# Twenty-two more unread products in TensorE's waits, ahead of the second states and around the gated output and norm of chunk 0

## The chip, the cores and the metric

The kernel runs on all 8 cores of one Trainium2 chip; each core takes 16 of the 128 batch rows, with 32 steps of 128 features each, and the cores exchange nothing. The metric is the device time in microseconds of the slowest core, as the median of several runs.

## The reference, cut to what matters

Two blocks follow each other, each a residual pair of an attention part and a feed-forward part. The part that matters here is the second block's mixing layer. It solves one small linear system per batch row, step and head, and its 16 heads have 8 entries each. Then come a gate, a norm, an output product, a generated linear layer and a mixture of 8 experts, of which a token uses 2.

```python
h_kk = fexp * h_kk + einsum(bkt, kt);  h_kv = fexp * h_kv + einsum(bkt, vt)   # states
qs = cg_solve(h_kk + diag_lamb, qt);   ot = einsum('bhi,bhij->bhj', qs, h_kv) # solve, sum
og = o * sigmoid(x @ gate_w1 @ gate_w2)
og = og * rsqrt(mean(og * og) + eps);  x3 = x2 + (og * norm_weight) @ Wo      # gated output, norm
z  = x3 @ weight(mu) + bias                                                   # generated weights
xn = z * rsqrt(mean(z * z) + eps) * norm_scale                                # norm ahead of the experts
y  = sum over top-2 experts e of  w_e * (u * silu(gate)) @ W_down[e];  out = x3 + y + z
```

## The kernel before, in words

Each core's 512 tokens are two chunks of 256 (`c` is 0 or 1), and both go through the same steps, shifted against each other so that one chunk's work on VectorE lies beside the other's on TensorE. Every engine has its own program, written out by hand as a list of steps; an engine runs its list strictly in that order, and a step waits on semaphores for what it needs. So the order in `then` of TensorE's program, which the diff touches, is the order in which TensorE works.

The steps around the change, in TensorE's order, with the lines that a profile row carries:

- `m_forgets(1, n)` (line 1115): two products of 512 columns that sum the logarithms of the decays of chunk 1; between them `m_gate(1)` (line 975).
- `m_states(1, piece)` (line 1138): 8 heads each, one 128-column product a head, the states of chunk 1. The first needs `U` from VectorE (line 1916). ScalarE copies each piece out.
- `m_summed(0)` (line 1150): 8 products that add up the outputs of chunk 0, whose system VectorE has solved meanwhile. VectorE then gates (2050) and norms (2056 to 2076) them.
- `s_ogT(0)` (line 987), `s_x3T(0)` (1174, 1176), `s_t(0)` (1183, 1187), `s_z(0)` (975, 1193): the transpose, output product, generated layer, and z of chunk 0, each with a copy by ScalarE ahead of the next. VectorE sums the squares of z (line 2082), GpSimd takes the root, ScalarE scales.
- `s_znT(0)` (987) and `s_r1(0)` (1203): the transpose of the normed z and the logits of the router.
- `units.to(k)` emits units up to number k. A unit is half of an expert's hidden layer: `unit_up` (941, 942) is two products of 256 columns, ScalarE takes the silu, VectorE multiplies (line 1672, `p_hid`), and `unit_down` (957) is two products of 128 columns. The down product of unit u - 2 is emitted behind the up of unit u, and an up waits for the multiplication of the unit three before it. Units 36 to 51 are chunk 0's second mixture, units 52 to 67 chunk 1's.
- `m_summed(1)` (1150), `s_early(1)` (1161, 1162: two early terms), `s_ogT(1)` (987) and so on: the same for chunk 1.

VectorE, from its line 2076 on, runs the elimination and the substitution of chunk 1's systems, and the steps of chunk 0 (2082, 2094, 2107) and the units' multiplications stand at fixed places between.

An instruction of TensorE in the profile is half of a product in float32: every product is two instructions. The unread products, of which the kernel has seven already, come from this helper:

```python
def keep_clock(count):
    pe.wait_ge(*m_act[0].done(f"kept{PIECES[0] - 1}"))
    for _ in range(count):
        nc.tensor.matmul(ps[C:P, 6, CH:2 * CH], ident[:, 0:C], w_dn[:, 0, :, :].rearrange("p i d -> p (i d)")[:, 0:CH],
                         start=True, stop=True)
```

They write 64 partitions by 256 columns of bank 6 that nothing reads (line 982). Their wait is for the last copy of chunk 0's states, which is long past at every place of the change.

Of the kernel before, what the change touches and what calls it, by code (L numbers as in the profile page):

```python
# [706 lines left out]
def mixing_phase(nc, ctx, dram, ps, w, loaded, loaded_early, late, arena, x1, attention, out):  # L707
# [161 lines left out]
    def tile_(ap, n):  # L869
        return ap[:, n * P:(n + 1) * P]  # L870
# [16 lines left out]
    def pieces(c, piece):  # L887

        heads = PIECE_HEADS[c]
        n, first = piece * heads // H1, piece * heads % H1  # L890
        return n, first, heads, STATES[c][piece % 2]
# [25 lines left out]
    def tensor(pe):  # L917
# [54 lines left out]
        def by_tile(bank, lhsT, rhs, **kw):  # L972

            for n in tiles:
                last = nc.tensor.matmul(tile_(bank, n), tile_(lhsT, n), rhs, start=True, stop=True)
            return last
# [8 lines that stand above are left out]
        def turned(bank, x):  # L985
            for n in tiles:
                last = nc.tensor.transpose(tile_(bank, n), tile_(x, n), ident[:])
            return last
# [38 lines left out]
        def f_x1T(c):  # L1027

            pe.wait_ge(*attention["x1"].done("x1", (c + 1) * NC - 1))
            if c == 0:  # L1030

                pe.wait_ge(*su_act.done("dk"))
            turned(F_BANK[c], of_tokens(c)).then_inc(f_pe[c]("x1T"), 1)

        def f_y(c):
            pe.wait_ge(*f_dve[c].done("xm"))
            nc.tensor.matmul(F_BANK[c], w2c[:], xm, start=True, stop=True).then_inc(f_pe[c]("y"), 1)

        def f_r0(c):
            if c == 0:  # L1040
                pe.wait_ge(loaded, LOADED)
            pe.wait_ge(*f_dve[c].done("yT"))
            for n in tiles:
                last = nc.tensor.matmul(F_BANK[c][:, n * EXPERTS:(n + 1) * EXPERTS], tile_(yT[c], n), w_r0[:], start=True, stop=True)
            last.then_inc(f_pe[c]("r0"), 1)

        def k_x2T(c):


            pe.wait_ge(acc, END[c] // 2)  # L1050
            turned(M_BANK[c][0], acc0[c]).then_inc(k_pe[c]("x2T"), 1)

        def k_kx(c):
            pe.wait_ge(*k_dve[c].done("xk"))
            if c == 0:
                pe.wait_ge(*su_act.done("uw1"))
            by_tile(M_BANK[c][1], xk[c], kwT[:]).then_inc(k_pe[c]("kx"), 1)
# [48 lines left out]
        def m_forgets(c, n):  # L1106

            pe.wait_ge(*m_pool[c].done(f"fm{n}"))
            if n == 0:

                pe.wait_ge(*g_dve[c].done("fb0"))
            else:

                pe.wait_ge(*m_act[c].done("gate"))
            nc.tensor.matmul(FA_BANKS[c][n], same_batch[:], fm[:, n].rearrange("p h n -> p (h n)"), start=True,
                             stop=True).then_inc(m_pe[c](f"fa{n}"), 1)

        def m_states(c, piece):

            n, first, heads, state = pieces(c, piece)  # L1120
            if first == 0:
                pe.wait_ge(*m_act[c].done(f"db{n}"))
                pe.wait_ge(*m_dve[c].done(f"U{n}"))
            if piece >= 2:

                pe.wait_ge(*m_act[c].done(f"kept{piece - 2}"))
            elif c == 0:

                pe.wait_ge(*(g_dve[c].done("span0") if piece else m_act[c].done("q")))
            elif piece == 0:  # L1130

                pe.wait_ge(*m_act[c].done("k"))
            else:

                pe.wait_ge(*m_act[c].done("v"))
                pe.wait_ge(*g_dve[c].done("span0"))
            for h in range(heads):
                last = nc.tensor.matmul(state[:, h, :], blocks[:, n, first + h].rearrange("p b n -> p (b n)"), U_[:, n, :, first + h],  # L1138
                                        start=True, stop=True)
            last.then_inc(m_pe[c](f"st{piece}"), 1)  # L1140
# [12 lines left out]
        def s_early(c):  # L1153

            pe.wait_ge(*m_act[0].done(f"kept{PIECES[0] - 1}"))
            pe.wait_ge(*k_act[c].done("x2T"))
            pe.wait_ge(*su_dve.done("ub"))
            if c:
                pe.wait_ge(*s_dve[c - 1].done("raw"))
                pe.wait_ge(*s_act[c - 1].done("t"))  # L1160
            nc.tensor.matmul(S_BANK[1], ident[:], x2T[c], start=True, stop=False, skip_group_check=True)
            nc.tensor.matmul(T_BANK, Ub[:], to_tokens[:, c * CH:(c + 1) * CH], start=True, stop=False, skip_group_check=True)

        def s_ogT(c):
            pe.wait_ge(*m_dve[c].done("ogn"))
            if c:
                pe.wait_ge(*s_act[c - 1].done("res"))
            turned(S_BANK[0], o1[c]).then_inc(s_pe[c]("ogT"), 1)

        def s_x3T(c):  # L1170

            pe.wait_ge(*s_act[c].done("ogT"))
            pe.wait_ge(*su_dve.done("wo"))
            nc.tensor.matmul(S_BANK[1], wo1[:], ogT[c], start=False, stop=True, skip_group_check=True).then_inc(s_pe[c]("x3T"), 1)
            for n in tiles:
                nc.tensor.matmul(tile_(S_BANK[0], n), tile_(ogT[c], n), wo1[:], start=(n == 0), stop=False, skip_group_check=True)
# [12 lines left out]
        def s_z(c):  # L1189
            pe.wait_ge(*s_act[c].done("t"))  # L1190
            by_tile(S_BANK[1], tK[c], vmat[:]).then_inc(s_pe[c]("z"), 1)
            for n in tiles:
                last = nc.tensor.matmul(tile_(S_BANK[0], n), tile_(tK[c], n), vmat[:], start=False, stop=True, skip_group_check=True)
            last.then_inc(s_pe[c]("base"), 1)

        def s_znT(c):
            pe.wait_ge(*s_act[c].done("zn"))
            turned(S_BANK[1], zn[c]).then_inc(s_pe[c]("znT"), 1)
# [31 lines left out]
        def then():  # L1230
            units.to(11)
            f_x1T(1)
            units.to(12)
            f_y(1)
            units.to(14)
            f_r0(1)
            units.to(18)
            generated_weights()
            units.flush(0)
            units.to(20)  # L1240
            k_x2T(0)
            units.to(21)
            k_kx(0)
            units.to(24)
            k_scores(0, 0)
            k_scores(0, 1)
            units.to(36)
            k_mix(0, 0, 0)
            units.flush(1)
            k_mix(0, 0, 1)  # L1250
            k_mix(0, 1, 0)
            k_mix(0, 1, 1)
            k_x2T(1)
            k_y(0)
            k_kx(1)
            m_project(0)
            k_scores(1, 0)
            k_scores(1, 1)
            m_gate_rank(0)
            m_forgets(0, 0)  # L1260
            m_gate(0)
            m_forgets(0, 1)
            m_states(0, 0)
            m_states(0, 1)
            m_states(0, 2)
            m_states(0, 3)
            m_states(0, 4)
            m_states(0, 5)
            m_states(0, 6)
            m_states(0, 7)  # L1270
            k_mix(1, 0, 0)
            k_mix(1, 0, 1)
            k_mix(1, 1, 0)
            k_mix(1, 1, 1)
            k_y(1)
            m_project(1)
            m_gate_rank(1)
            s_early(0)
            m_forgets(1, 0)
            m_gate(1)  # L1280
            m_forgets(1, 1)
            m_states(1, 0)
            m_states(1, 1)
            m_states(1, 2)
            m_summed(0)
            m_states(1, 3)
            s_ogT(0)
            s_x3T(0)
            s_t(0)
            s_z(0)  # L1290
            s_znT(0)
            s_r1(0)
            units.to(48)
            m_summed(1)
            units.to(51)
            s_early(1)
            keep_clock(3)
            s_ogT(1)
            keep_clock(1)
            s_x3T(1)  # L1300
            keep_clock(2)
            s_t(1)
            keep_clock(1)
            s_z(1)
            units.to(52)
            s_znT(1)
            units.flush(2)
            units.to(53)
            s_r1(1)
            units.to(68)  # L1310
            units.flush(3)
# [1229 lines left out]
```

## Time and profile before

| | |
|---|---|
| median of 3 runs | 310.93 us (310.78 to 311.02) |
| the profiled execution | 311.03 us |
| its span, slowest core (core 4) | 309.4 us |
| spans of cores 0 to 7 | 309.3, 309.0, 309.2, 307.4, 309.4, 306.7, 309.2, 309.4 us |
| mean granted clock of TensorE, cores 0 to 7 | 0.937, 0.947, 0.937, 0.925, 0.947, 0.926, 0.947, 0.932 |
| busy on core 4: TensorE, VectorE, ScalarE, GpSimd | 262.2, 200.5, 125.4, 56.7 us |

The span is the time from a core's first to its last instruction; 1.6 us of the profiled execution lie around the slowest one. Times inside a trace count from the start of that core's span. A granted clock of 1.00 is 2.4 GHz, one of 0.50 is 1.2 GHz, and a slice with a value between them saw a change. A row "x48" merges 48 instructions, and a number in square brackets is the idle time of the engine ahead of the row, with what ended it. Ends of TensorE's instructions are modelled, so starts are the safer times.

### The profile page before, as it was taken

The page shows a single profiled execution, that of the slowest core. Times are in us where ns is not written, and L with a number is a line of the kernel's source. Part 1 is how long each engine was busy: PE and PEld are TensorE (multiplying, and loading weights), DVE is VectorE, ACT ScalarE, POOL GpSimd, SP SyncE. Part 2 cuts the span into 40 slices and gives each one's busy share as a digit, 9 for nine tenths or more (in the row PEclk, how much of TensorE's full clock was granted, in tenths as well). Part 3 has the DMA queues.
Part 4 walks back from the last instruction along what each step waited for, and adds up shares of the span by engine and source line. Part 5 has one row for each costly group of instructions (what it writes and reads, how often), then busy time and mean ns, then how long its engine had stood idle before and what let it go on. Part 6 is the DMA issues. An engine that isn't in the chain of part 4 may idle for free.

```text
span 309.4 us, 5668 instructions; the slowest of 8 cores (306.7 to 309.4 us)
## 1 busy us (share of the span) xinstructions
PE 262.2 (85%) x1759; PEld 215.5 (70%) x1759; DVE 200.5 (65%) x437; ACT 125.4 (41%) x266; POOL 56.7 (18%) x66
## 2 busy tenths in 40 slices
PE   5988579898899999998984997838966897998994
PEld 5844345656788978997981997518955686867893
DVE  1439589896773534658478689999566998513431
ACT  2001333434654565676045830325222343315643
POOL 4103332313021131114220000300001012002122
PEclk9999799999999999999998699785985599999999
DMA  6999920000000002100000000000000000000000
GB/s 129 325 334 307 336 94 2 0 4 2 2 1 2 0 3 46 21 0 0 2 1 1 2 0 2 0 1 0 2 0 1 0 0 4 0 0 19 0 3 18
DMA packets 7242, 12.89 MB, mean 42 GB/s; under 512 B 4023, under 2 KB 6173, under 8 KB 6445
## 3 DMA queue, kind: packets, MB, share of 16 engines
q1 hardware_dynamic: 7213, 12.53, 13.6%
q8 instruction: 15, 0.25, 0.3%
q14 instruction: 14, 0.11, 0.1%
HBM read 12.02 MB, written 0.51 MB: 40 GB/s over the span
## 4 chain that ended last, share of the span: by engine, by line
PE 53%; DVE 22%; issue 13%; ACT 6%; POOL 3%; DVEq 1%; DMA 1%; ACTq 0%; POOLq 0%
PE ps L1138 8%; PE ps L941 7%; PE ps L957 7%; PE ps L942 7%; PE ps L258 3%; PE ps L218 2%; DVE shared L473 2%; PE ps L1150 2%; PE ps L1076 2%; DVE shared L548 2%; DVE shared L467 2%; POOL shared L444 2%; ACT shared L1325 1%; PE ps L326 1%; PE ps L1067 1%
## 5 line engine op out<-in xcount | busy, mean ns | idle before, releaser
L1672 DVE TENSOR_TENSOR p_hid<-p_sil,ps 128x256 f32<-128x256 f32 x68 | 27.9, 417 | 32.5 <-ACT p_sil L1325 32.2
L1325 ACT ACTIVATE p_sil<-ps 128x256 f32<-128x256 f32 x68 | 25.5, 385 | 37.0 <-PE ps L942 33.0
L1138 PE MATMUL ps<-shared,w_w 128*128 128x128 f32 x128 | 28.8, 398 | 9.5 <-DVE shared L1916 6.2
L1138 PEld LDWEIGHTS ps<-shared,w_w 128*128 128x128 f32 x128 | 26.8, 248 | 12.2 <-issue 11.3
L258 PE MATMUL ps<-shared 128*128 128x512 f32 x48 | 24.8, 648 | 2.1 <-ACT shared L399 1.3
L957 PEld LDWEIGHTS ps<-w_w,p_hid 128*128 128x128 f32 x144 | 20.9, 191 | 4.9 <-issue 3.4
L1325 ACT ACTIVATE p_scaled<-ps,p_cw 128x128 f32<-128x128 f32 x68 | 21.2, 367 | 6.8 <-PE ps L957 2.4
L957 PE MATMUL ps<-w_w,p_hid 128*128 128x128 f32 x144 | 21.9, 277 | 1.4 <-DVE p_hid L1672 1.4
L1325 ACT ACTIVATE shared<-ps 128x256 f32<-128x256 f32 (+4 forms) x28 | 12.6, 478 | 24.7 <-PE ps L1138 7.7
L941 PE MATMUL ps<-p_yT,w_w 128*128 128x256 f32 x72 | 21.8, 385 | 0.0
L957 PEld LDWEIGHTS ps<-w_w_dn,p_hid 128*128 128x128 f32 x128 | 18.4, 191 | 4.8 <-issue 3.5
L942 PE MATMUL ps<-p_yT,w_w 128*128 128x256 f32 x72 | 21.4, 379 | 0.0
L957 PE MATMUL ps<-w_w_dn,p_hid 128*128 128x128 f32 x128 | 19.6, 278 | 1.6 <-DVE p_hid L1672 1.5
L941 PE MATMUL ps<-p_xnT,w_w_up 128*128 128x256 f32 x64 | 20.9, 410 | 0.0
L1606 POOL TENSOR_TENSOR p_res<-p_res,p_scaled 128x256 f32<-128x256 f32 x16 | 11.9, 746 | 47.3 <-ACT p_scaled L1325 47.1
L942 PE MATMUL ps<-p_xnT,w_w_up 128*128 128x256 f32 x64 | 20.2, 399 | 0.0
L1606 POOL TENSOR_TENSOR p_acc<-p_acc,p_scaled 128x256 f32<-128x256 f32 x16 | 13.8, 862 | 32.7 <-ACT p_scaled L1325 32.6
L1325 ACT ACT_TABLE_LOAD x13 | 16.7, 1283 | 3.5 <-PE ps L942 3.3
L258 PEld LDWEIGHTS ps<-shared 128*128 128x128 f32 x48 | 9.1, 209 | 10.6 <-issue 10.4
L942 PEld LDWEIGHTS ps<-p_yT,w_w 128*128 128x128 f32 x72 | 13.7, 190 | 1.8
L1076 PE MATMUL ps<-w_ident,shared 128*128 128x128 f32 x128 | 14.8, 275 | 0.0
L1076 PEld LDWEIGHTS ps<-w_ident,shared 128*128 128x128 f32 x128 | 14.6, 192 | 0.0
(236 smaller groups left out, 498.6 us busy)
## 6 DMA issues: line engine op xcount, KB each, us to landing
w_w<-w SPq DMA_DIRECT2D x1, 2304.0 KB
w_w_up<-w_up SPq DMA_DIRECT2D x1, 2048.0 KB
shared<-w_qkv SPq DMA_DIRECT2D x1, 1536.0 KB, 8.9
late<-early_rows SPq DMA_DIRECT2D x1, 1183.0 KB, 11.4
w_w<-w SPq DMA_DIRECT2D x1, 1152.0 KB
w_w_dn<-w_dn SPq DMA_DIRECT2D x1, 1024.0 KB
shared<-w_out SPq DMA_DIRECT2D x1, 512.0 KB, 10.6
w_own_heads<-own_heads SPq DMA_DIRECT2D x1, 256.0 KB
```

The costliest lines, as they stand in the source:

```text
L218: last = nc.tensor.matmul(down_gates[:, b, :, :].rearrange("p g a -> p (g a)"), condT[:, b:b + 1].broadcast_to([C, P]), w_dgb, start=True, ...
L258: last = nc.tensor.matmul(bank[:, j * 512:(j + 1) * 512], xnT[:, tile, :], w_qkv[:, part * INNER + j * 512:part * INNER + (j + 1) * 512], ...
L444: nc.gpsimd.tensor_tensor(rot[:, 1, POOL_ROPE], rc[:, 1, POOL_ROPE], rs[:, 1, POOL_ROPE], ALU.add).then_inc(b_pool("k"), 1)
L467: nc.vector.tensor_tensor(rc[:, i, :].rearrange("p (h f) -> p h f", f=HD), psum.rearrange("p (h f) -> p h f", f=HD), cos[:].unsqueeze(1).b ...
L941: nc.tensor.matmul(bank[:, 0:CH], wa, x_in, start=True, stop=True)
L942: nc.tensor.matmul(bank[:, CH:2 * CH], wb, x_in, start=True, stop=True).then_inc(up, 1)
L957: last = nc.tensor.matmul(tile_(DOWN_BANKS[u // 2 % 2], n), tile_(hid[:, u % RING, :], n), weights, start=(which == 0 and n == 0), stop=(w ...
L1076: last = nc.tensor.matmul(tile_(M_BANK[c][0], n), prod[:, (n * H1 + o) * D:(n * H1 + o + 1) * D], ident[:], start=(o == 0), stop=(o == H1 ...
L1138: last = nc.tensor.matmul(state[:, h, :], blocks[:, n, first + h].rearrange("p b n -> p (b n)"), U_[:, n, :, first + h], start=True, stop= ...
L1325: return nc.scalar.activation(out_, in_, func, **kw)
L1606: tt(total, before, scaled[:, at % 2, :], ALU.add).then_inc(acc, 1)
L1672: tt(hid[:, u % RING, :], sil[:, u % RING, :], UP_BANK[u % RING][:, CH:2 * CH], ALU.mult).then_inc(mul, 1)
```

## The change

Five calls of `keep_clock` are added to TensorE's list: nine products ahead of the second chunk's states, three ahead of chunk 0's `s_ogT`, one ahead of its `s_x3T`, seven ahead of its `s_znT`, and two ahead of `s_early(1)`. Nothing else changes, on any engine.

```diff
             m_forgets(1, 0)
             m_gate(1)
             m_forgets(1, 1)
+            keep_clock(9)
             m_states(1, 0)
             m_states(1, 1)
             m_states(1, 2)
             m_summed(0)
             m_states(1, 3)
+            keep_clock(3)
             s_ogT(0)
+            keep_clock(1)
             s_x3T(0)
             s_t(0)
             s_z(0)
+            keep_clock(7)
             s_znT(0)
             s_r1(0)
             units.to(48)
             m_summed(1)
             units.to(51)
+            keep_clock(2)
             s_early(1)
             keep_clock(3)
             s_ogT(1)
```

On TensorE, from the last product of the forgets to the logits of chunk 0, the rows of the changed kernel against those of before (line, operation, output and inputs, shape, number of products):

```order
 L1115 MATMUL ps<-shared,w_same_batch 128x512
+L982 MATMUL ps<-w_w_dn,w_ident 64x256 x9
 L1138 MATMUL ps<-shared,w_w 128x128 x24
 L1150 MATMUL ps<-late,w_ident 128x256 x8
 L1138 MATMUL ps<-shared,w_w 128x128 x8
+L982 MATMUL ps<-w_w_dn,w_ident 64x256 x3
 L987 MATMUL ps<-w_ident,shared 128x128 x2
+L982 MATMUL ps<-w_w_dn,w_ident 64x256
 L1174 MATMUL ps<-shared,w_wo 128x256
...
 L1193 MATMUL ps<-w_vmat,shared 128x128 x2
+L982 MATMUL ps<-w_w_dn,w_ident 64x256 x7
 L987 MATMUL ps<-w_ident,shared 128x128 x2
 L1203 MATMUL ps<-w_w_r,p_xnT 128x8 x2
```

The unread products stand where TensorE waits for VectorE or ScalarE, and the order of all else is kept.

On TensorE, from the last down product ahead of chunk 1's early terms to its output product, in the changed kernel:

```order
L957 MATMUL ps<-w_w_dn,p_hid 128x128 x2
L982 MATMUL ps<-w_w_dn,w_ident 64x256 x2
L1161 MATMUL ps<-p_x2T,w_ident 128x256
L1162 MATMUL ps<-w_to_tokens,p_Ub 30x256
L982 MATMUL ps<-w_w_dn,w_ident 64x256 x3
L987 MATMUL ps<-w_ident,shared 128x128 x2
L982 MATMUL ps<-w_w_dn,w_ident 64x256
L1174 MATMUL ps<-shared,w_wo 128x256
```

The first row of line 982 is new; the other two stood there before.

## Rows read from the trace of the kernel before

**Rows 1.** Timeline of TensorE's products, core 4 (start us, us, engine, line, operation).
```profile
205.15 2.05 PE L1115 MATMUL ps<-shared,w_same_batch 128*128 128x512 f32 x2 [0.62 <-ACT shared L1325]
211.38 10.78 PE L1138 MATMUL ps<-shared,w_w 128*128 128x128 f32 x48 [4.18 <-DVE shared L1916]
221.98 3.63 PE L1150 MATMUL ps<-late,w_ident 128*128 128x256 f32 x16
...
230.73 0.41 PE L987 MATMUL ps<-w_ident,shared 128*128 128x128 f32 x2 [1.63 <-DVE shared L2076]
231.87 0.90 PE L1174 MATMUL ps<-shared,w_wo 128*128 128x256 f32 x2 [0.74 <-ACT shared L1325]
...
235.68 0.71 PE L975 MATMUL ps<-w_vmat,shared 30*128 30x128 f32 x4
...
240.22 0.66 PE L987 MATMUL ps<-w_ident,shared 128*128 128x128 f32 x2 [3.39 <-ACT shared L1325]
...
242.44 1.20 PE L941 MATMUL ps<-p_xnT,w_w_up 128*128 128x256 f32 x2
...
247.88 0.68 PE L957 MATMUL ps<-w_w_dn,p_hid 128*128 128x128 f32 x4 [0.94 <-DVE p_hid L1672]
...
262.50 3.69 PE L1150 MATMUL ps<-shared,w_ident 128*128 128x256 f32 x16 [1.75 <-DVE shared L2043]
...
271.03 1.51 PE L982 MATMUL ps<-w_w_dn,w_ident 128*64 128x256 f32 x6
272.52 0.41 PE L987 MATMUL ps<-w_ident,shared 128*128 128x128 f32 x2
```

**Rows 2.** Timeline of VectorE, core 4, 229 to 275 us.
```profile
237.32 0.42 DVE L2082 TENSOR_REDUCE p_ms<-shared 128x2 f32<-128x256 f32 x1 [1.58 <-ACT p_res L1325]
...
247.21 0.42 DVE L1672 TENSOR_TENSOR p_hid<-p_sil,ps 128x256 f32<-128x256 f32 x1
...
251.66 0.41 DVE L1672 TENSOR_TENSOR p_hid<-p_sil,ps 128x256 f32<-128x256 f32 x1
```

**Rows 3.** Single microseconds, core 4: length, busy per engine, granted clock, DMA share, GB/s.
```profile
215.00:216.00 1.00, 1.00 (x6) 0.96 (x6) 0.90 (x4) 0.72 (x1) 0.00 (x0) 0.95 0.00 0
...
232.00:233.00 1.00, 1.00 (x5) 0.89 (x5) 0.96 (x2) 0.12 (x1) 0.00 (x0) 0.59 0.00 0
...
238.00:239.00 1.00, 0.00 (x0) 0.00 (x0) 0.91 (x3) 0.00 (x0) 0.78 (x1) 1.00 0.02 8
239.00:240.00 1.00, 0.00 (x0) 0.00 (x0) 1.00 (x2) 0.55 (x2) 0.36 (x1) 0.50 0.00 0
```

**Rows 4.** Chain of waits, core 4 (start us, us, what).
```profile
232.78 0.86 PE ps L1176 x4
...
275.78 0.60 PE ps L1183 x16
276.38 0.64 PE ps L1187 x4
```

**Rows 5.** Timeline of TensorE, core 4, the states of chunk 0.
```profile
171.12 14.33 PE L1138 MATMUL ps<-shared,w_w 128*128 128x128 f32 x64 [3.35 <-ACT w_w L1325]
```

**Rows 6.** One microsecond of the same stretch, core 4.
```profile
174.00:175.00 1.00, 1.00 (x7) 0.95 (x6) 0.90 (x2) 0.28 (x1) 0.00 (x0) 0.93 0.00 0
```

**Rows 7.** Timeline of TensorE, core 7, second states and first sum.
```profile
210.33 10.80 PE L1138 MATMUL ps<-shared,w_w 128*128 128x128 f32 x48 [6.18 <-DVE shared L1916]
220.95 3.63 PE L1150 MATMUL ps<-late,w_ident 128*128 128x256 f32 x16
```

**Rows 8.** One microsecond of the same stretch, core 7.
```profile
216.00:217.00 1.00, 1.00 (x6) 0.97 (x6) 0.69 (x4) 0.00 (x0) 0.00 (x0) 0.81 0.00 0
```

**Rows 9.** Timeline of TensorE, core 2, chunk 0's x3T and L1183.
```profile
231.46 0.67 PE L1174 MATMUL ps<-shared,w_wo 128*128 128x256 f32 x2 [0.74 <-ACT shared L1325]
...
232.75 1.03 PE L1183 MATMUL ps<-p_x3T,p_Uw 128*30 128x32 f32 x16 [0.18 <-ACT p_x3T L1325]
```

**Rows 10.** Timeline of ScalarE, core 4, the silu of unit 40.
```profile
250.94 0.38 ACT L1325 ACTIVATE p_sil<-ps 128x256 f32<-128x256 f32 x1 [0.97 <-PE ps L942]
```

## The prediction

> **What bounds the kernel now.** I read the views in this order: the page's busy shares, the chain of waits, TensorE's timeline on the slowest core, VectorE's timeline, and the granted clock by single microseconds. No engine is full, so each stage has to be read by the wait that ends last in it. The change lies in four of TensorE's gaps between 207 and 272 us.
>
> TensorE's timeline [rows 1] gives the frame. The last product of the forgets starts at 205.15, the second states start at 211.38 because VectorE delivers their input only then (4.18 us idle, released by line 1916), the sum over them starts at 221.98, the transpose ogT of chunk 0 at 230.73 after 1.63 us of idle, the product x3T at 231.87 after 0.74 us, its z at 235.68, the transpose znT at 240.22 after 3.39 us of idle, the first expert of the second mixture at 242.44, its first down product at 247.88, the second sum at 262.50, and chunk 1's transpose ogT at 272.52.
>
> VectorE's timeline [rows 2] shows one wait for TensorE that costs something: the sum of squares at 237.32 stood 1.58 us behind the square of z. Everything after it, the elimination of chunk 1 with the units' products between, runs without another stop that the view reports, up to the outputs that release the second sum at 262.50 [rows 1]. So a microsecond won ahead of 237.32 arrives at 262.50, unless a unit's product is late.
>
> The clock [rows 3]: a mean of 0.95 over 215 to 216 says that TensorE was at half clock (1.2 GHz) for the first 0.1 us, and at full clock (2.4 GHz) from 215.1. Read so, it fell at 232.2, right after the two waits around ogT, was full again in the slice from 238, and at half all through the slice from 239, inside the 3.39 us wait for znT.
>
> **The change part by part.** It adds 22 products and nothing else. Each is 256 columns wide and writes a part of a bank that nobody reads. At half clock as many columns (four instructions of 128, a product being two instructions) take 0.86 us [rows 4], at full clock half of that, 0.43 us; the three unread products that the kernel has from 271.03 fit that, with under 1.5 us [rows 1]. What stands behind them on TensorE waits for them, in order.
>
> Nine in front of the second states. The products of the forgets begin at 205.15 and the clock is then at half; 512 columns take 1.72 us, so the nine begin at 206.87. The states may start at 211.38. All at half clock the nine need 7.74 us, to 214.6; all at full clock 3.87 us, to 210.7. So the price depends on when the clock returns. In front of chunk 0's states TensorE resumed at 171.12 [rows 5] and the clock was back at 174.14 [rows 6], 3.02 us later; at the second states it took from 211.38 to 215.1, 3.7 us [rows 1, 3]; on core 7 from 210.33 [rows 7] to 216.4 [rows 8], 6.1 us. Counted from 205.15 this gives 208.2, 208.9 or 211.2. The work left then runs at 0.43 us: the nine end at 211.4, 211.7 or 212.9. I take the first two, since work goes on unbroken there as in their rows: 0.2 us late, with 0 and 1.5 us as bounds, and 3.2 us if unread products do not bring the clock back at all.
>
> What do the states win from a faster clock? Between the first state and the sum lie 10.60 us on core 4 (211.38 to 221.98) with half clock for the first 3.7 us, and 10.62 us on core 7 (210.33 to 220.95) with half clock for 6.1 us [rows 1, 3, 7, 8]. The same work takes the same time at either level, so nothing is won, and the 0.2 us goes straight into the sum and chunk 0's chain. The Trainium skill (TensorE: Matmul & The Clock Gate, "Back-to-back issue gap") has the distance between products follow the array's clock, twice as long at the half one. By it the nine would win half of 3.7 us here, 1.8 us; the two rows contradict it for these products, and the sum goes by them.
>
> Three and one around ogT. They need 1.29 us in an idle of 1.63 us and 0.43 us in one of 0.74 us [rows 1], so these four fit and cost nothing. If the cover were gone they would cost 1.7 us. They take away the pause after which the clock fell at 232.2. With full clock, x3T to L1183 takes 1.29 us, as on core 2, whose x3T took 0.67 us where core 4's took 0.90 us [rows 1, 9]; L1183 and L1187 take 0.60 and 0.64 us, as in chunk 1 [rows 4]. That is 2.53 us from x3T to z, against 3.81 us now (231.87 to 235.68): 1.28 us won. VectorE could take up to its 1.58 us of idle, so it all counts.
>
> Seven in front of znT. At full clock 3.0 us in a wait of 3.39 us: hidden, price nothing; at half clock 6.0 us, 2.6 us too late. With the clock held by the three and the one I take the first. They keep the clock up to znT, so that znT, the logits and the first three ups run at full clock. These are not what VectorE waits for: its next unit product starts at 247.21 straight behind its own work [rows 2].
>
> But they make a new gap. The sum of squares moves 1.28 us forward, and so do the first unit product (to 245.93) and the first down product (247.88 to 246.60). The ups of units 36 to 38 now run at full clock: 6 products of 0.43 us from about 240.8 (znT at 238.9, and an estimate of 1.9 us from there to the first up, which is 2.22 us now with some of it at half clock), done by 243.4. Between 243.4 and 246.6 TensorE has nothing to do, over 3 us, and no unread product stands there. The nearest row is the wait of 3.39 us in front of znT, in which the clock fell [rows 1, 3]; the shorter 1.75 us in front of the second sum is the other end. I expect the fall, and then units 39 and 40 run at half clock. With 3.0 us until it returns [rows 5, 6], TensorE does 1.5 us less work in that time. VectorE's product for unit 40 follows 3.78 us after that first down product (251.66), and ScalarE's silu ends 0.34 us ahead of it (250.94 and 0.38 us) [rows 1, 2, 10]. So VectorE now waits 1.5 less about 0.3, 1.2 us. Bounds: nothing if the clock stays, 2.7 us if the return takes 6.1 us.
>
> Two in front of the early sums of chunk 1. TensorE works without a gap from 262.50 to ogT of chunk 1, and its three unread products from 271.03 at 0.43 us end at 272.3, 0.2 us ahead of ogT at 272.52 [rows 1]. Two more need 0.86 us with nothing to hide in but those 0.2 us: 0.7 us late (bounds 0, if ogT's input is later than that, and 0.9), and the whole end of chunk 1 hangs on ogT.
>
> Sum: -1.28 + 0.2 + 1.2 + 0.7 = +0.8 us on the profiled execution, 311.03 to 311.85. The median of the three runs was 0.10 us lower, 310.93, so 311.7 us.
>
> **The rivals.**
> *No new fall.* If the clock survives the new gap, or the units have more slack than I read, the 1.2 us goes: -0.4 us, 310.6 us, not slower. For it: 1.75 us of idle did not lower the clock. Against it: 3.39 us did. It decides at the gap's length.
> *The nine come back late or never.* 1.5 or 3.2 us instead of 0.2: 313.0 to 314.7 us. For it: core 7's 6.1 us; and no row shows half-width products bringing the clock back. Against: work is unbroken from 205.15.
> *A later return behind the new gap*, 2.7 us instead of 1.2: 313.2 us. Same row of core 7.
> *The last two are hidden, and no new fall.* -1.28 + 0.2, about 309.9 us. For it: only 0.2 us of slack is seen; against: TensorE is without a gap there.
> *The states do follow the clock.* As a mechanism here: half of 3.7 us won in front of the sum, 1.8 us, 309.9 us. The page named above would give this; both cores' 10.6 us speak against it.
> *The clock falls all the same.* Then z gains nothing, and the seven at half clock end 2.6 us after znT could start; with the nine and the two +3.5 us, 314.4 us.
>
> **How the numbers follow.** Differences under 0.2%, 0.62 us, cannot be told from none. Forecast 0.40; its stall and its nine each vary by some tenths, so 0.26 of it is slower and 0.14 within the bound. No new fall 0.24, of which 0.02 faster. Nine late 0.14 and late return 0.04, slower. Last two hidden 0.12 and states by the clock 0.04, faster. Falls all the same 0.02, slower. Together faster 0.18, within 0.36, slower 0.46. The likeliest is the forecast, 311.7 us, its own range 311.2 to 312.4. The range reaches down to the case without a new fall and its spread, 310.2, and up to the near end of the nine coming late and the late return, 313.2; what lies outside is the hidden two, the states and the worst of the nine, under 2 in 10.
>
> **What would show it.** Clock: back by about 208 to 209, full from there to 243 or later, then half between about 246 and 250. States starting within 0.4 us of VectorE's release; first state to sum 10.6 us as before. x3T to z about 2.5 us. VectorE's idle in front of the sum of squares gone or under 0.4 us; a new idle of about a microsecond in front of unit 40's product. Second sum to ogT of chunk 1 10.7 us instead of 10.02. Wrong would be: states more than 1 us late, no half clock near 247, or ogT no later against the second sum.

## The result and the profile after

The changed kernel takes 313.59 us (median of 4 runs, 313.56 to 313.67), the kernel before, beside it on the same chip, 310.98 us (310.78 to 311.09): a ratio of 1.0087, interval 1.0074 to 1.0100. It is 2.6 us slower, where 0.8 us were predicted, and 0.4 us above the range. The profiled execution took 313.67 us.

The first view is the list of spans (us from the first to the last instruction of a core, and its mean granted clock), changed kernel:

```profile
core 0: 308.7 us, clock 0.956
core 1: 311.5 us, clock 0.970
...
core 3: 312.1 us, clock 0.965
...
core 6: 308.0 us, clock 0.978
...
```

The reader is to see two groups. Cores 2 and 4 to 7 end at 307.4 to 308.0 us, below every core of before but two. Cores 1 and 3 end some 4 us later, and core 0 lies between. All eight run the same program, and the span of core 3 sets the time. In each of the four timed runs the slowest span was 312.0 or 312.1 us while three to six cores stayed at 309.0 or below, and which cores were late changed from run to run. So the question is what happens on a late core and not on the others.

The timeline of TensorE's products on core 3, the slowest (start us, us, and in brackets the idle time ahead); it answers to [rows 1] of core 4 before:

```profile
204.68 2.05 PE L1115 MATMUL ps<-shared,w_same_batch 128*128 128x512 f32 x2 [0.62 <-ACT shared L1330]
206.66 4.78 PE L982 MATMUL ps<-w_w_dn,w_ident 128*64 128x256 f32 x18
211.37 10.72 PE L1138 MATMUL ps<-shared,w_w 128*128 128x128 f32 x48
221.91 3.63 PE L1150 MATMUL ps<-late,w_ident 128*128 128x256 f32 x16
...
230.66 0.41 PE L987 MATMUL ps<-w_ident,shared 128*128 128x128 f32 x2 [0.20 <-DVE shared L2081]
...
231.80 0.67 PE L1174 MATMUL ps<-shared,w_wo 128*128 128x256 f32 x2 [0.15 <-issue]
...
234.35 0.68 PE L975 MATMUL ps<-w_vmat,shared 30*128 30x128 f32 x4
...
235.41 3.23 PE L982 MATMUL ps<-w_w_dn,w_ident 128*64 128x256 f32 x14
238.87 0.41 PE L987 MATMUL ps<-w_ident,shared 128*128 128x128 f32 x2 [0.23 <-ACT shared L1330]
...
240.43 0.68 PE L941 MATMUL ps<-p_xnT,w_w_up 128*128 128x256 f32 x2
...
246.53 1.20 PE L957 MATMUL ps<-w_w_dn,p_hid 128*128 128x128 f32 x4 [3.26 <-DVE p_hid L1677]
...
263.98 3.69 PE L1150 MATMUL ps<-shared,w_ident 128*128 128x256 f32 x16 [2.04 <-DVE shared L2048]
...
271.53 1.08 PE L982 MATMUL ps<-w_w_dn,w_ident 128*64 128x256 f32 x4
...
273.71 1.51 PE L982 MATMUL ps<-w_w_dn,w_ident 128*64 128x256 f32 x6
275.15 0.44 PE L987 MATMUL ps<-w_ident,shared 128*128 128x128 f32 x2
```

Up to znT it goes as predicted. The states start at 211.37 straight behind the nine, the first sum at 221.91 (221.98 before), x3T to z takes 2.55 us (3.81 before). From the first to the second sum it then takes 42.07 us, where it was 40.52 before and should have become shorter. From the second sum to chunk 1's ogT it takes 11.17 us, where it was 10.02.

The same stretch on core 6, which ended 4.1 us earlier:

```profile
203.91 4.10 PE L982 MATMUL ps<-w_w_dn,w_ident 128*64 128x256 f32 x18
210.16 10.71 PE L1138 MATMUL ps<-shared,w_w 128*128 128x128 f32 x48 [2.16 <-DVE shared L1921]
220.69 3.63 PE L1150 MATMUL ps<-late,w_ident 128*128 128x256 f32 x16
...
245.32 0.68 PE L957 MATMUL ps<-w_w_dn,p_hid 128*128 128x128 f32 x4 [3.27 <-DVE p_hid L1677]
259.95 3.69 PE L1150 MATMUL ps<-shared,w_ident 128*128 128x256 f32 x16 [1.75 <-DVE shared L2048]
```

Its nine end in the wait for the states' input, of which 2.16 us are left. It has the same new gap ahead of the first down product, 3.27 us, but that product takes 0.68 us where core 3's takes 1.20. From there to the second sum it needs 14.63 us, core 3 17.45: the 2.82 us between them is the whole stall. From the first to the second sum core 6 takes 39.26 us, 1.26 less than before, which is z's gain.

The granted clock (the third number from the end of a row) on core 3 in single microseconds, against [rows 3]:

```profile
208.00:209.00 1.00, 1.00 (x6) 0.68 (x5) 0.90 (x3) 1.00 (x2) 0.00 (x0) 0.96 0.00 0
232.00:233.00 1.00, 0.92 (x6) 0.67 (x5) 1.00 (x2) 0.38 (x1) 0.00 (x0) 1.00 0.00 0
...
245.00:246.00 1.00, 0.00 (x0) 0.00 (x0) 0.90 (x5) 0.00 (x0) 0.00 (x0) 0.81 0.00 0
246.00:247.00 1.00, 0.47 (x2) 0.50 (x3) 0.98 (x4) 0.00 (x0) 0.00 (x0) 0.50 0.00 0
...
252.00:253.00 1.00, 1.00 (x7) 0.95 (x7) 0.30 (x1) 0.86 (x3) 0.00 (x0) 0.78 0.00 0
```

A mean of 0.96 in the slice from 208 puts the return at 208.1, 3.4 us after the last product of the forgets began. The clock stays full through 232, where it fell before, falls at 245.6 in the new gap (0.81 in that slice), and is back at 252.4 (0.78), 5.9 us after TensorE went on at 246.53. On core 0 it came back earlier:

```profile
247.00:248.00 1.00, 1.00 (x7) 0.91 (x6) 0.88 (x4) 0.28 (x1) 0.00 (x0) 0.73 0.00 0
```

Its first down product began at 244.67, the clock was full at 247.5, 2.9 us later, and its span is 308.7 us. There the second sum follows 15.95 us behind the first down product, 1.3 more than on core 6: this core pays about the 1.2 us that was predicted. On core 1 the return took 6.0 us (246.00 to 252.0), and the same stretch 17.45 us. On core 6 and the four others that ended early, the clock stays full from 217 at the latest to the end of these rows at 278.

What the late return does to VectorE and ScalarE on core 3, to be read against [rows 2, 10]; first VectorE:

```profile
235.96 0.42 DVE L2087 TENSOR_REDUCE p_ms<-shared 128x2 f32<-128x256 f32 x1 [0.29 <-ACT p_res L1330]
245.86 0.42 DVE L1677 TENSOR_TENSOR p_hid<-p_sil,ps 128x256 f32<-128x256 f32 x1
...
252.70 0.42 DVE L1677 TENSOR_TENSOR p_hid<-p_sil,ps 128x256 f32<-128x256 f32 x1 [2.04 <-ACT p_sil L1330]
...
262.61 2.36 DVE L2048 TENSOR_TENSOR shared<-shared 128x1024 f32<-128x1024 f32 x2
273.29 0.43 DVE L2081 TENSOR_TENSOR shared<-shared 128x256 f32<-128x256 f32 x1
```

and ScalarE's silu for unit 40:

```profile
252.14 0.38 ACT L1330 ACTIVATE p_sil<-ps 128x256 f32<-128x256 f32 x1 [2.18 <-PE ps L942]
```

The idle ahead of the sum of squares is 0.29 us instead of 1.58, so z's gain arrived. Unit 40's multiplication, 4.45 us behind unit 36's before (247.21 to 251.66), is 6.84 us behind it now: VectorE stands still for 2.04 us, for a silu that waits for ups at half clock. From unit 36's multiplication to the outputs (line 2048) it takes 16.75 us where it took 13.92 (247.21 to 261.13), which is 2.8 us again. The last VectorE row belongs to the end: ogT's input is done at 273.7, and ogT starts at 275.15, behind the unread products.

So the account of the slowest core is: z -1.3, stall +2.8, the two at the end +1.15, the nine nothing to +0.3 (on core 3 VectorE had the states' input ready at 210.79, which on core 6 was 0.25 us ahead of the start; the states start at 211.37). The experiments test each term by itself.

### The profile page after: what moved, and what is told of

Its sections match the earlier page's. It is cut to its first block, busy times and chain, and to the rows that moved or that the text cites. A ratio compares the mean times of both kernels' runs of the same rounds, so it can differ in the third digit from the quotient of the medians.

```text
span 312.1 us, 5761 instructions; the slowest of 8 cores (307.4 to 312.1 us)
## 1 busy us (share of the span) xinstructions
PE 271.6 (87%) x1803; PEld 218.5 (70%) x1803; DVE 201.2 (64%) x437; ACT 124.9 (40%) x266; POOL 56.4 (18%) x66
## 4 chain that ended last, share of the span: by engine, by line
PE 56%; DVE 22%; issue 11%; ACT 5%; POOL 2%; DVEq 1%; DMA 1%; POOLq 0%; ACTq 0%
PE ps L1138 8%; PE ps L957 8%; PE ps L941 7%; PE ps L942 7%; PE ps L982 3%; DVE shared L548 3%; PE ps L258 3%; DVE shared L473 3%; DVE shared L467 3%; PE ps L218 2%; PE ps L1150 2%; PE ps L1076 2%; PE ps L975 2%; PE ps L326 1%; PE ps L1067 1%
## 5 line engine op out<-in xcount | busy, mean ns | idle before, releaser
L258 PE MATMUL ps<-shared 128*128 128x512 f32 x48 | 26.4, 686 | 2.1 <-ACT shared L399 1.3
L957 PEld LDWEIGHTS ps<-w_w_dn,p_hid 128*128 128x128 f32 x128 | 19.9, 204 | 7.6 <-issue 6.0
L957 PE MATMUL ps<-w_w_dn,p_hid 128*128 128x128 f32 x128 | 20.8, 291 | 4.6 <-DVE p_hid L1677 4.6
L1330 ACT ACTIVATE p_scaled<-ps,p_cw 128x128 f32<-128x128 f32 x68 | 21.2, 367 | 6.8 <-PE ps L957 2.4
L941 PE MATMUL ps<-p_xnT,w_w_up 128*128 128x256 f32 x64 | 20.4, 401 | 0.0
L942 PE MATMUL ps<-p_xnT,w_w_up 128*128 128x256 f32 x64 | 20.0, 395 | 0.0
L982 PE MATMUL ps<-w_w_dn,w_ident 128*64 128x256 f32 x58 | 15.1, 401 | 0.0
```

What stands on the lines that cost most here:

```text
L258: last = nc.tensor.matmul(bank[:, j * 512:(j + 1) * 512], xnT[:, tile, :], w_qkv[:, part * INNER + j * 512:part * INNER + (j + 1) * 512], ...
L941: nc.tensor.matmul(bank[:, 0:CH], wa, x_in, start=True, stop=True)
L942: nc.tensor.matmul(bank[:, CH:2 * CH], wb, x_in, start=True, stop=True).then_inc(up, 1)
L957: last = nc.tensor.matmul(tile_(DOWN_BANKS[u // 2 % 2], n), tile_(hid[:, u % RING, :], n), weights, start=(which == 0 and n == 0), stop=(w ...
L1330: return nc.scalar.activation(out_, in_, func, **kw)
```

## The experiments

All of them only add or leave out unread products, so what is computed stays the same. Diffs are against the kernel named. Ratios are to the kernel before, timed beside each of them; its medians there were 311.09 (first to fourth), 310.77 (fifth to eighth) and 310.85 us (the last three). Where runs from different sets are compared, each is first set against its own kernel before: the changed kernel is 2.61 us above it.

**Without the two.** Against the changed kernel:

```diff
             units.to(51)
-            keep_clock(2)
             s_early(1)
```

> The changed kernel without the two products ahead of the early sums of chunk 1; the other twenty stay. Theory: from the second sum (line 1150) to chunk 1's transpose ogT it takes 10.02 us again instead of 11.17, and nothing before that moves, so 1.15 us come off the changed kernel's 313.6: 312.4 us. Rival, the two are hidden behind ogT's input: 10.02 again between the two, but the same time, 313.6 us, as another input of the end takes over.

312.07 us, ratio 1.0034 (1.0023 to 1.0046): 1.0 us above the kernel before, so the two cost 1.6 us here. Second sum to ogT is 9.98 us on its slowest core (264.28 to 274.26 on core 7). The rival that the end hides them is out. The gain is more than the 1.15 us expected. Its five runs lie 1.2 us apart (311.57 to 312.75), those of the changed kernel 0.1, so part of it may be that the stall was not always at its worst; this is not shown. The run of the two alone, below, has no stall and gives 1.27, with 1.15 inside its interval.

**The new gap filled.** Against the changed kernel:

```diff
             s_r1(0)
+            units.to(38)
+            unit_up(38)
+            keep_clock(7)
+            unit_down(36)
+            units.next = 39
             units.to(48)
```

> The changed kernel with seven more unread products, between the up products of unit 38 and the down products of unit 36, where TensorE waits 3.26 us for VectorE. Theory (the fall in the new gap and its late return cost the slowest core what its second sum shows): the clock stays full from about 208 to the end on every core, unit 40's multiplication follows without a stop, and from the first to the second sum every core takes 39.3 us as core 6 does, where core 3 took 42.1; so 2.8 us come off 313.6: 310.8 us. Rival (the second sum is late for another reason, the nine or the seven): the clock stays, the time does not, 313.6 us. Second rival (the seven themselves are late): a down product after 246.6 and 0.4 us or more of it given back, 311.2 us or above.

310.95 us, ratio 0.9994 (0.9986 to 1.0003): 0.14 us under the kernel before, and so 2.75 us better than the changed kernel, by seven more products of no use. TensorE's timeline on core 6 of this kernel, whose span is the longest of its profiled execution:

```profile
243.18 3.24 PE L982 MATMUL ps<-w_w_dn,w_ident 128*64 128x256 f32 x14
246.52 0.68 PE L957 MATMUL ps<-w_w_dn,p_hid 128*128 128x128 f32 x4
...
261.14 3.69 PE L1150 MATMUL ps<-shared,w_ident 128*128 128x256 f32 x16 [1.75 <-DVE shared L2053]
```

The gap is closed, the first down product takes 0.68 us, and from it to the second sum are 14.62 us; on the eight cores of this execution it is 14.61 to 14.63, and the granted clock stays full on all of them from 217 to 278. In the profile without the two, where the gap stayed open, the same stretch takes 14.6 us on three cores and 15.9 to 17.5 on the other five. So the stall comes from the fall at the new gap, and from nothing else ahead of the second sum.

**Without the nine.** Against the changed kernel:

```diff
             m_forgets(1, 1)
-            keep_clock(9)
             m_states(1, 0)
```

> The changed kernel without the nine products ahead of the second states; the other thirteen stay. Theory: the nine end 0.3 us after the states' input on the slowest cores and in its wait on the others, so without them the time is 313.3 to 313.6 us, with the same fall in the gap ahead of unit 36's down product on some cores. Rival (the nine are what costs, by delaying states and by when the clock returned): 311.0 us. Second rival (the nine keep the clock for what follows): a later return in the states moves the first sum, 314.4 us.

313.41 us, ratio 1.0068 (1.0056 to 1.0081). The fall is there without them (14.6 to 17.2 us from the first down product to the second sum, by core). They are not what costs.

**The gap filled and without the two**: both edits above together.

> The changed kernel with seven unread products in the gap ahead of unit 36's down product and without the two ahead of the early sums of chunk 1. Theory: both terms come off, 313.6 - 2.8 - 1.15 = 309.6 us, that is 1.3 us under the kernel before, which is the shorter way to z. Rival (the two costs hide one another, the end being held by something else too): 310.8 us, no better than with the gap filled alone.

309.81 us, ratio 0.9958 (0.9945 to 0.9971). The two terms add up: together they take off 3.9 us (from 2.61 above the kernel before to 1.28 below), where 2.8 and 1.15 were expected. What is left is faster than the kernel before. The next five runs put the parts into the kernel before, one by one.

**The nine alone.**

```diff
             m_forgets(1, 1)
+            keep_clock(9)
             m_states(1, 0)
```

> The kernel before with the nine products ahead of the second states and nothing else. Theory: they end 0.3 us after the states' input on cores at half clock and in TensorE's wait on the others, the states take 10.5 to 10.6 us to the sum at either clock, so the time is 311.0 to 311.4 us. Rival (the states gain from the clock that the nine bring back): 1 us or more less, 310.0 us or under. Second rival (the nine come back late): 1.5 us more, 312.5 us.

310.96 us, ratio 1.0006 (0.9997 to 1.0015): no difference that can be told. TensorE on core 7 of this kernel:

```profile
204.72 1.68 PE L1115 MATMUL ps<-shared,w_same_batch 128*128 128x512 f32 x2 [0.62 <-ACT shared L1326]
206.34 5.16 PE L982 MATMUL ps<-w_w_dn,w_ident 128*64 128x256 f32 x18
211.42 10.72 PE L1138 MATMUL ps<-shared,w_w 128*128 128x128 f32 x48
221.97 3.63 PE L1150 MATMUL ps<-late,w_ident 128*128 128x256 f32 x16
```

From the states to the sum it takes 10.55 us, with the clock full from 208.5 on; before it was 10.60 and 10.62 with half clock for the first 3.7 and 6.1 us [rows 1, 3, 7, 8]. The Trainium skill (TensorE: Matmul & The Clock Gate, "Back-to-back issue gap") has the distance between products double at half clock. The units' products behave like it here (the products of an up start 0.43 us apart at full clock and 0.85 at half, on core 3 of the changed kernel), the states' products do not. Why they do not stays open.

**The three, the one and the seven alone.**

```diff
+            keep_clock(3)
             s_ogT(0)
+            keep_clock(1)
             s_x3T(0)
             s_t(0)
             s_z(0)
+            keep_clock(7)
             s_znT(0)
```

> The kernel before with the three, the one and the seven products around chunk 0's gated output and norm, without the nine and the two. Theory: z comes 1.3 us earlier, and the fall that the new gap ahead of unit 36's down product brings costs the slowest core up to 2.8 us: 312.3 to 312.5 us, with the second sum 14.6 to 17.6 us behind that down product, by core. Rival (the fall needs the nine or the two as well): 14.6 us on every core, and 309.8 us.

312.17 us, ratio 1.0045 (1.0033 to 1.0058), 1.4 us more. From the first down product to the second sum it is 14.6 us on cores 1 and 5, 16.0 on cores 0 and 2, and about 17.5 on the other four. The fall needs neither the nine nor the two.

**The three and the one alone**, that is, without the seven.

```diff
+            keep_clock(3)
             s_ogT(0)
+            keep_clock(1)
             s_x3T(0)
```

> The kernel before with the three and the one around chunk 0's transpose ogT only, without the seven in front of znT. Theory (the gain is z's, the seven only move the fall of the clock from the wait for znT to the next one): z comes 1.3 us earlier; the clock falls in the wait for znT, around 239, and is back some 3 to 6 us after TensorE goes on at 239, by 242 to 245, before the first down product at about 246.5; so no unit is late and the time is 309.8 us. Rival (the gap ahead of unit 36's down product lowers the clock with or without the seven, or the return comes later than 246.5): a second sum up to 2.8 us later on the slowest core, 311 to 312.5 us.

309.42 us, ratio 0.9955 (0.9943 to 0.9968): 1.4 us under the kernel before, and 2.75 us under the run with the seven. TensorE's timeline on core 3, and the clock there:

```profile
238.66 0.66 PE L987 MATMUL ps<-w_ident,shared 128*128 128x128 f32 x2 [3.39 <-ACT shared L1327]
...
240.88 1.20 PE L941 MATMUL ps<-p_xnT,w_w_up 128*128 128x256 f32 x2
...
246.33 0.68 PE L957 MATMUL ps<-w_w_dn,p_hid 128*128 128x128 f32 x4 [0.52 <-DVE p_hid L1674]
...
260.96 3.69 PE L1150 MATMUL ps<-shared,w_ident 128*128 128x256 f32 x16 [1.75 <-DVE shared L2045]
```

```profile
239.00:240.00 1.00, 0.32 (x2) 0.00 (x0) 0.87 (x2) 0.47 (x1) 0.00 (x0) 0.50 0.00 0
...
245.00:246.00 1.00, 0.81 (x4) 0.39 (x2) 0.90 (x5) 0.21 (x2) 0.00 (x0) 0.93 0.00 0
```

The clock falls in the wait for znT and returns at 245.1, later than the 242 to 245 that I had expected, but still ahead of the first down product at 246.33. On the eight cores it returns 0.4 to 2.0 us ahead of that product. The ups of units 36 to 38 run at half clock in between, and their slowness fills the gap: TensorE waits 0.52 us there and not 3.26. To the second sum it is 14.6 us on all eight cores. In the kernel before, too, half clock behind znT fell on ups that nothing waited for (0.94 us of idle behind them [rows 1]); the seven made these ups fast and moved the half clock onto work that VectorE waits for.

**The three, the one, the seven, and the gap filled** (the sixth run with the fill of the second).

> The kernel before with the three, the one and the seven, and seven more in the gap ahead of unit 36's down product; without the nine and the two. Theory (the nine are worth nothing here): 0.2 us under the version that has the nine as well, so 309.6 us, 14.6 us from the first down product to the second sum on every core. Rival (the nine's clock is what keeps the rest steady): the clock falls somewhere between 231 and 247 on some core, and 310.5 us or above.

309.51 us, ratio 0.9955 (0.9941 to 0.9968). Fourteen more products than in the seventh run, and the same time. Against the fourth run, which has the nine as well, the difference is inside the intervals.

**The two alone.**

```diff
             units.to(51)
+            keep_clock(2)
             s_early(1)
```

> The kernel before with the two products ahead of the early sums of chunk 1 and nothing else. Theory: ogT's input from VectorE arrives when the three products that stand there already end, so all of the two's time is late, 11.15 us from the second sum to ogT instead of 10.0: 1.15 us more, 311.9 us. Rival (the 1.5 us that the changed kernel lost with them in time are theirs): 312.3 us. Second rival (a slack of 0.2 us and 0.43 us a product, as predicted): 0.7 us more, 311.5 us.

312.12 us, ratio 1.0041 (1.0029 to 1.0054), 1.27 us more. TensorE on core 4, and the row of VectorE that ends ogT's input:

```profile
269.70 1.08 PE L982 MATMUL ps<-w_w_dn,w_ident 128*64 128x256 f32 x4
...
271.88 1.51 PE L982 MATMUL ps<-w_w_dn,w_ident 128*64 128x256 f32 x6
273.32 0.44 PE L987 MATMUL ps<-w_ident,shared 128*128 128x128 f32 x2
```

```profile
271.45 0.42 DVE L2077 TENSOR_TENSOR shared<-shared 128x256 f32<-128x256 f32 x1
```

ogT's input is done at 271.9 and ogT starts at 273.32; from the second sum (262.15) it is 11.17 us. The two take 1.0 us from their start to the early sum at 270.71, half a microsecond each, and all of it is late. The rest of the 1.15 us are tenths in the steps next to them. There was next to no slack to take it up. In the kernel before, VectorE on core 4 shows

```profile
271.81 0.43 DVE L2076 TENSOR_TENSOR shared<-shared 128x256 f32<-128x256 f32 x1
```

so ogT's input was done at 272.24, 0.28 us ahead of ogT, and chunk 0's ogT starts 0.15 us behind the end of that row even where TensorE is waiting for it (230.58 to 230.73).

**The three alone.**

```diff
+            keep_clock(3)
             s_ogT(0)
```

> The kernel before with the three products ahead of chunk 0's transpose ogT and nothing else. Theory: the wait of 1.63 us ahead of ogT is the one that lowers the clock, the one of 0.74 us ahead of x3T does not by itself, so z comes 1.3 us earlier as with the four: 309.4 us. Rival (both waits together lower it): the clock falls behind ogT on some cores, z gains nothing there, and the slowest core keeps the time of before, 310.8 us.

309.50 us, ratio 0.9955 (0.9943 to 0.9967), the same as with the four. TensorE on core 5, the slowest:

```profile
231.67 0.67 PE L1174 MATMUL ps<-shared,w_wo 128*128 128x256 f32 x2 [0.83 <-ACT shared L1326]
...
234.22 0.68 PE L975 MATMUL ps<-w_vmat,shared 30*128 30x128 f32 x4
```

The wait ahead of x3T is still there, and x3T to z takes 2.55 us, as on all eight cores. The wait of 1.63 us ahead of ogT is the one that matters. Three of the 22 products give the whole gain.

**The seven alone.**

```diff
             s_z(0)
+            keep_clock(7)
             s_znT(0)
```

> The kernel before with the seven products in front of znT and nothing else; the clock still falls around ogT. Theory (the seven take the wait in which the clock fell, and open the next one): two or three of them run at half clock and the rest at full, znT is up to 1 us late, the ups of units 36 to 38 run at full clock and end 2 to 3 us before the first down product at about 247.9; the clock falls there on some cores and the second sum comes up to 2.8 us later, with no gain at z to set against it: 312 to 313.6 us. Rival (the gap is too short for a fall, or the seven keep the clock down): no late unit, 310.8 to 311.2 us.

314.39 us, ratio 1.0105 (1.0084 to 1.0125), above the expected 312 to 313.6. TensorE on core 4, the slowest of the profiled execution:

```profile
237.04 5.84 PE L982 MATMUL ps<-w_w_dn,w_ident 128*64 128x256 f32 x14
242.81 0.44 PE L987 MATMUL ps<-w_ident,shared 128*128 128x128 f32 x2
...
249.67 0.68 PE L957 MATMUL ps<-w_w_dn,p_hid 128*128 128x128 f32 x4 [2.43 <-DVE p_hid L1673]
...
264.31 3.69 PE L1150 MATMUL ps<-shared,w_ident 128*128 128x256 f32 x16 [1.75 <-DVE shared L2044]
```

Without the three and the one the seven run at half clock on some cores, almost to their end: 5.84 us, and znT is 21.2 us behind the first sum (221.61) where it was 18.24 before. This I had priced for two or three of them only. On other cores the seven fit and the fall comes in the gap behind, as on core 2, where the second sum follows 16.2 us after the first down product. Cores 3 and 7 have both: from the first to the second sum they take 44.2 us, where the cores of the kernel before took 40.5 to 41.4. They had reached the first sum early, at 219.5, so the profiled execution, with 312.76 us, is shorter than most of the timed ones. By an estimate from these rows, a core with both that reaches the first sum at 221.6, as core 4 does, ends 1.5 us later than core 4, which is about the time of the longer runs.

## Why the prediction was wrong, point by point

The direction was right, and so were most of the mechanisms; two sizes were not. The prediction's step that failed first is the stall behind the new gap: "With 3.0 us until it returns [rows 5, 6], TensorE does 1.5 us less work in that time", hence 1.2 us. The clock returned 5.9 us after the restart on the slowest core. Units 39 and 40 ran at half clock throughout, and the stall was 2.8 us in the trace and 2.75 us by the runs that take the fall away. The figure 2.7 us stood in the prediction as a bound and as a rival, "a later return behind the new gap", with a chance of 0.04 and 313.2 us. That is what happened, with the underpriced two on top.

The wrong turn was how the row was chosen. There were three returns to choose from (3.02, 3.7 and 6.1 us), and I took the shortest, without a reason. It fits core 0 (2.9 us, a stall of 1.3). But the time is that of the slowest of eight cores, and after the same gap the eight had anything from no fall to a return after 6.0 us. In all four timed runs the slowest span was within 0.1 us of core 3's, so the worst row should have been the forecast and not the bound. The prediction also let the length of the gap decide whether the clock falls at all, and that step failed too: the same 3.27 us was followed by a fall on three cores and by none on five. That the time still came out slower rests on the slowest of eight cores.

The second term is the two ahead of the early sums: 0.7 us predicted, with 0.9 as the upper bound; 1.15 us in the trace, 1.27 us alone. Two things were off. A product was priced at 0.43 us from four instructions of another line [rows 4], although the kernel's own three unread products took 1.51 us [rows 1], 0.5 each. And the slack of 0.2 us was not there: [rows 1] has the three end at ogT's start, 272.5, and not at 272.3.

The other terms held. z's gain: -1.28 predicted, 2.55 us from x3T to z measured, -1.4 us in the run of the four alone. The nine: 0.2 predicted, 0.19 us in their run, with an interval around nothing, and 0.3 us in the trace. The states do not follow the clock, as [rows 1, 7] had said. The fall in the new gap came at 245.6, and the three and the one alone kept the clock through z. The prediction has the seven open the new gap and win nothing that VectorE waits for, but it did not draw the conclusion that the change is better without them; they are the 2.75 us. Together the measured terms are -1.4 + 0.2 + 2.75 + 1.27 = +2.8 us, against the +2.6 us of the changed kernel.

What stays open is why after one and the same gap of 3.27 us the clock falls on some cores and not on others, and returns after 2.9 or after 6.0 us; no run here steers it. The Trainium skill (TensorE: Matmul & The Clock Gate, "What's actually happening") says that the point of the change varies, by half a microsecond either way. The trace agrees that it varies, but by more: in one execution the returns came 2.9, 5.9 and 6.0 us after TensorE went on, and the measurement decides.

## What to carry to other kernels

Before a wait of TensorE is filled, look at what runs behind it: half clock on work that nobody waits for is free, and filling the wait can move the half clock onto work that is waited for. Price a term that depends on the moment of a clock change by the worst of the rows when the time is that of the slowest of several cores. Take an unread product's price from rows of its own kind, and count it in full wherever the next instruction's input does not come visibly later.

## What the runs showed of the hardware that was not expected

A gap of 3.27 us did not lower the granted clock on five of eight cores of the changed kernel (full on core 6 through the gap and behind it), and lowered it on three. After it, TensorE was at half clock for as long as 6.0 us of unbroken work (core 1). A fall can also come in the middle of work: on core 6, whose states started at 210.16 behind an idle of 2.16 us, the clock fell at 212.9 and was back at 216.3, and the states took no longer for it. Three of the other four cores without a fall in the new gap show the same. Unread products that write only 64 partitions did not stand in the way of a return: on core 3 it came at 208.1, amid the nine that began at 206.66.
